# Where the queries' lengths and a rounding of gate weights stand in a one-core Perceiver block

### Which function is being tuned?

```python
mixed = silu(causal_dwconv(mixed, conv_w))          # q, k, v
q = q * rsqrt(sum(q * q, -1, keepdims=True) + EPS) * DK ** -0.5
k = k * rsqrt(sum(k * k, -1, keepdims=True) + EPS)
core = gated_delta_rule(q, k, v, g, beta)
core = core * rsqrt(mean(core * core, -1, keepdims=True) + EPS) * gate_norm_w
core = core * silu(z)
h = resid + core @ W_out
x = zrms(h, w_ln2)
...
gate_h, up_h = x @ W_gate_e, x @ W_up_e             # 8 experts, 2 taken
```

### What was edited?

The four products of the lengths move from level 5, where they wrote bank 2, to a place between the output products of batch 0 and batch 1, where they write bank 0. VectorE reads them there, ahead of the mean squares; the semaphore of the old reading goes, and the second transposes of values wait on the query heads that used bank 2. ScalarE's first rounding of gate weights moves behind the copies of level 6, and GpSimd's second remainder moves behind the two powers.

```diff
@@ gpsimd
             gate_up_lo(0)
-            gate_up_lo(1)
             for b in range(2):
                 pool.wait_ge(s["ms_done"], b + 1)
                 nc.gpsimd.tensor_tensor(s_("f", 4 * b, 4 * b + 4), ..., ALU.pow).then_inc(s["f_done"], 1)
+            gate_up_lo(1)
             gate_up_lo(2)
@@ tensor
             def value_transposes(b):
                 if b == 1:
-                    pe.wait_ge(s["n2_read"], 1)
+                    pe.wait_ge(s["aq_done"], 4)
...
-                    if b == 1 and lv == 5:
-                        pe.wait_ge(s["sq_done"], 2)
-                        pe.wait_ge(s["aq_done"], 4)
-                        lengths(bank[2], q_squares)
                     pe.wait_ge(s["t_done"], 2 * (lv - 1) + b + 1)
                     pe.wait_ge(s["xt_done"], 2 * (lv - 1) + b + 1)
...
                 last.then_inc(s["o_mm"], 1)
+                if b == 0:
+                    pe.wait_ge(s["sq_done"], 2)
+                    lengths(bank[0], q_squares)
             for h in range(4, HV):
                 project_z(h)
@@ scalar
             silu_v(1)
             silu_z(0)
-            gate_up_hi(0)
             copy_xt(6)
             keep_columns(6)
+            gate_up_hi(0)
             gate_up_hi(1)
@@ vector
-                if lv == 5:
-                    dve.wait_ge(s["n2_done"], 2)
-                    V.tensor_scalar(s_("eq"), bank[2][:, 0:HK], ...).then_inc(s["n2_read"], 1)
                 if lv in Q_HEADS:
                     query_heads(Q_HEADS[lv][1])
...
             values(1)
-            dve.wait_ge(s["n2_read"], 1)
+            dve.wait_ge(s["n2_done"], 2)
+            link(V.tensor_scalar(s_("eq"), bank[0][:, 0:HK], ...))
```

More of the change, by code:

```diff
@@ L234, in perceiver @@
             proj_bank tap0_done conv_done silu_done z_done zs_done
-            tanh_kb k_done sq_done n2_done n2_read kn_in decay_done exp_decay dt_done gram_done aw_done vT_done bv_done
+            tanh_kb k_done sq_done n2_done kn_in decay_done exp_decay dt_done gram_done aw_done vT_done bv_done
             an_T x_done t_mm t_done xt_T xt_done xx_mm zt_mm za_done zb_done o_mm osq_done ms_done f_done core_dve core_act zo_done raw_v core_T wo_hi wo_lo coreT_done
@@ L1439, in _ @@
                     taps(1, 3, (1,))
-                if lv == 5:
-                    dve.wait_ge(s["n2_done"], 2)
-                    V.tensor_scalar(s_("eq"), bank[2][:, 0:HK], P * RMS_EPS, P * RMS_EPS * RMS_EPS, ALU.mult, ALU.add).then_inc(s["n2_read"], 1)
                 if lv in Q_HEADS:
@@ L1448, in _ @@
             values(1)
-            dve.wait_ge(s["n2_read"], 1)
+            dve.wait_ge(s["n2_done"], 2)
+            link(V.tensor_scalar(s_("eq"), bank[0][:, 0:HK], P * RMS_EPS, P * RMS_EPS * RMS_EPS, ALU.mult, ALU.add))
             def mean_squares(b):
```

### Where does the old version spend its time?

How to read it: one execution, slowest core, us unless ns; L and a number is a source line. 1 busy time by engine, 2 the same in 40 slices (tenths; PEclk the granted TensorE clock), 3 DMA queues, 4 the chain that set the end, 5 groups by cost and what they waited for, 6 DMA issues and landing times.

```text
span 221.7 us, 3939 instructions
## 1 busy us (share of the span) xinstructions
PE 215.1 (97%) x1407; PEld 185.4 (84%) x1407; DVE 155.2 (70%) x342; ACT 151.5 (68%) x276; POOL 123.3 (56%) x91
## 2 busy tenths in 40 slices
PE   8999999999999999999989999989999999999994
PEld 3746888888888888889978999976999989999994
DVE  3147988887888887957887775665325579788793
ACT  3468888888888889667495775882625758677660
POOL 2149877666667669463799955550002525455431
PEclk9999999999999999999999999999999999999999
DMA  6999999999999905499000000064971678960000
GB/s 206 398 420 432 419 427 425 418 422 425 427 427 426 413 22 182 200 353 417 1 0 1 3 0 3 0 250 151 407 333 22 220 328 282 402 265 0 4 0 24
DMA packets 8532, 52.96 MB, mean 239 GB/s; under 512 B 953, under 2 KB 1217, under 8 KB 6466
## 3 DMA queue, kind: packets, MB, share of 16 engines
q1 hardware_dynamic: 8496, 52.71, 59.5%
q10 hardware_dynamic: 18, 0.01, 0.0%
HBM read 52.59 MB, written 0.13 MB: 238 GB/s over the span
## 4 chain that ended last, share of the span: by engine, by line
PE 85%; DVE 6%; ACT 4%; issue 3%; POOLq 1%; POOL 1%; DVEq 0%; ACTq 0%
PE psum L505 27%; PE psum L583 9%; PE psum L500 8%; PE psum L561 7%; PE psum L587 5%; PE psum L862 4%; PE psum L715 3%; PE psum L733 2%; PE psum L868 2%; PE psum L515 2%; PE psum L766 1%; PE psum L496 1%; PE psum L603 1%; DVE ring L1527 1%; PE psum L811 1%
## 5 line engine op out<-in xcount | busy, mean ns | idle before, releaser
L412 POOL TENSOR_TENSOR ctx_parts<-ring,ctx_parts 128x1024 fp32r<-128x1024 f32 (+1 forms) x26 | 54.8, 2129 | 21.2 <-ACT ctx_parts L940 21.2
L488 POOL TENSOR_TENSOR h_lo<-ring,h_hi 128x512 fp32r<-128x512 f32 x16 | 23.5, 1466 | 45.9 <-ACT h_hi L1182 37.9
L940 ACT ACTIVATE ctx_parts<-ring 128x1024 fp32r<-128x1024 f32 (+1 forms) x26 | 24.5, 952 | 12.6 <-PE psum L587 11.2
L505 PE MATMUL psum<-xT,late_sb 128*128 128x128 f32 x224 | 26.3, 276 | 0.1
L505 PEld LDWEIGHTS psum<-xT,late_sb 128*128 128x128 f32 x224 | 25.5, 192 | 0.3 <-DVE xT L1536 0.3
L583 PE MATMUL psum<-ctx_parts,probsT_hi 128*128 128x512 f32 x91 | 25.7, 399 | 0.0
L505 PE MATMUL psum<-late_sb,work 128*128 128x384 f32 (+1 forms) x68 | 25.5, 507 | 0.0
L1243 DVE TENSOR_REDUCE smalls<-psum 128x1 f32<-128x896 f32 x14 | 15.3, 1091 | 12.4 <-PE psum L561 6.8
L583 PEld LDWEIGHTS psum<-ctx_parts,probsT_hi 128*128 128x128 f32 x91 | 16.2, 189 | 3.1 <-issue 0.5
L1267 DVE TENSOR_TENSOR probsT_lo<-psum,probsT_hi 128x512 fp32r<-128x512 f32 (+1 forms) x26 | 15.0, 618 | 4.0 <-ACT probsT_hi L947 4.0
L505 PEld LDWEIGHTS psum<-late_sb,work 128*128 128x128 f32 x68 | 11.9, 190 | 6.5 <-issue 1.9
(11 more groups left out here) (292 smaller groups left out, 493.4 us busy)
## 6 DMA issues: line engine op xcount, KB each, us to landing
late_sb<-in_ctx_T SPq DMA_DIRECT2D x14, 896.0 KB, 11.2
ring<-in_ctx SPq DMA_DIRECT2D x14, 896.0 KB, 11.3
late_sb<-in_late SPq DMA_DIRECT2D x10, 828.0 KB, 11.5
late_sb<-in_experts SPq DMA_DIRECT2D x8, 1024.0 KB, 5.1
late_slots<-in_experts SPq DMA_DIRECT2D x8, 1024.0 KB, 7.6
early_sb<-in_early SPq DMA_DIRECT2D x1, 512.0 KB, 3.6
early_sb<-in_early SPq DMA_DIRECT2D x1, 465.0 KB, 10.0
work<-in_levels SPq DMA_DIRECT2D x1, 416.0 KB, 10.9
```

The lines of the kernel that those rows point to most:

```text
L412: nc.gpsimd.tensor_tensor(ctxNv[1][:, r % 2, at], ring[:, r, at], ctxNv[0][:, r % 2, at], ALU.subtract).then_inc(s["ctx_lo"], 1)
L488: nc.gpsimd.tensor_tensor(hT[1][:, e % 2, at, :], h32[:, at, :], hT[0][:, e % 2, at, :], ALU.subtract).then_inc(s["h_lo_done"], 1)
L505: last = nc.tensor.matmul(o, lhs(c), rhs(c), start=(c == 0), stop=(c == n - 1))
L940: nc.scalar.activation(ctxNv[0][:, r % 2, QUADS[q]], ring[:, r, QUADS[q]], ACT.Copy).then_inc(s["ctx_hi"], 1)
```

### How fast was the old version?

| | |
|---|---|
| median of 3 runs | 223.75 us |
| profiled execution, own time | 223.47 us |
| its span in the profile | 221.7 us |
| TensorE busy | 215.1 us, 97% |
| VectorE busy | 155.2 us, 70% |
| ScalarE busy | 151.5 us, 68% |
| GpSimd busy | 123.3 us, 56% |
| chain that ended last, TensorE's share | 85% |

### Faster or slower?

The edit cost 1.0% of the run time.

The changed kernel takes 225.51 us (median of 7 runs, 225.19 to 228.16) against 223.87 us for the kernel before beside it (7 runs, 223.71 to 224.22). The ratio is 1.0102, with a 95% interval of 1.0082 to 1.0123: slower by 1%, and outside the range. The medians alone give 1.0073; the ratio is higher because three of the seven runs took 226.89 to 228.16 us. The profiled execution took 225.19 us, its span is 223.4 us (221.7 before). Later runs more than 1.5% above the fastest of their kernel are left out of the ratios: three of 34 of the kernel before (228.93 to 229.42 us) and one of six of the last variant of the kernel before (228.92 us).

The account below looks back on a forecast made before the run. Bound: TensorE's own order of work and short hand-overs to ScalarE and VectorE. Returning 0.6 us in level 5 and spending 0.8 us between output batches moves the end about +0.15 us, to 223.9 us; range 223.35 to 224.4.

Parts of the forecast that it names:

- Taking the queries' squared lengths out of level 5 returns 0.6 us, at most 0.7: Level 5: the second batch's product starts at about 128.3 us, returning 0.6 us to level 6 and the first output products.
- The lengths cost 0.8 us between the output products of the two batches, net 0.15 us: Between the output batches: eight matmuls add 0.8 us on TensorE, so the end moves by about +0.15 us.
- The first batch's powers come 0.5 us earlier: First output batch: squares, mean squares and power come some 0.5 us earlier, so VectorE waits less for GpSimd's power.
- The chain goes from the last projection to the SiLU and to ScalarE's scaling of head 3: Ahead of the transposes (139.72 us): head 3 waits for the second gates' SiLU (138.69 us), however early its factor is.
- GpSimd's second remainder runs until about 142 us by its 2.4 us, well before the products that need it: Behind the powers: GpSimd's remainder takes 2.4 us, until about 142 us, well before the products that need it.

Follow-up runs that it names:

- the last variant of the kernel before: The kernel before with GpSimd's second remainder behind the powers and the third held until VectorE has scaled both batches' heads: 225.66 us, ratio 1.0067.

### Why was the prediction wrong?

The main cause of the slowdown is the move that the forecast of 223.9 us took for free: GpSimd's second remainder of the gate weights (the weights less their rounded part), put behind the two powers of the output's root mean square. It runs from 140.04 to 142.40 us, just where VectorE scales the heads of batch 1, and one scaling of 128x128 elements, read from SBUF and written to it, takes 1.72 us instead of 0.28. With that remainder put back ahead of the powers the kernel took 1.0011 times the time of before; with it held until the heads were scaled, 1.0016; with it left in place but the heads scaled from PSUM, where TensorE's products arrive, 1.0015; moved alone in the kernel before, and with the next remainder held back, it cost 1.0067.

Point by point:

- *Taking the queries' squared lengths out of level 5 returns 0.6 us, at most 0.7.* Right within 0.1 us. Less the 0.37 us by which the changed trace is late before the change begins, the second batch's product begins 0.68 us earlier in the chain (128.74 us, where 129.05 stood) and ends 0.55 us earlier, and the products Z behind level 6 begin 0.54 us earlier.
- *The lengths cost 0.8 us between the output products of the two batches, net 0.15 us.* The mechanism is right, the size a little low. The lengths take 0.79 us there, but the output products, cut in two, take 1.05 + 1.00 us for 1.94, so 0.90 us is spent for 0.54 returned. The last projection of gates z ends 0.35 us late, and the kernel with the remainder held until the heads were scaled measures 0.36 us (1.0016, with 1.0001 to 1.0032 as its interval).
- *The first batch's powers come 0.5 us earlier.* Half right. After the same correction the squares are done 0.54 us earlier, but VectorE has to wait for the lengths (until 136.63 us) and turn them into their term before the mean squares, and the powers begin at 137.79 us, only 0.25 us earlier.
- *The chain goes from the last projection to the SiLU and to ScalarE's scaling of head 3.* It did in the kernel before, and again with the remainder held until the heads were scaled. In the changed kernel it leaves at the SiLU for VectorE's gated output and scaling of batch 1, which had been done in time before.
- *GpSimd's second remainder runs until about 142 us by its 2.4 us, well before the products that need it.* Here is the step that failed. The end was about right (142.40 us), and no product waited. The forecast asked only who waits for the remainder's result, and not whom the remainder holds up while it runs: that term was put at nothing. The second transposes of the scaled heads begin 1.12 us late by the trace: 0.35 us of that are the lengths', 0.77 us the wait. The transposes, arriving at an idle TensorE, then take 0.66 us in the chain for 0.44. Together 0.35 + 0.77 + 0.22 = 1.34 us, against the 1.35 us by which the output projection begins late in the chain.

The timed ratio is larger than that trace, 1.0102, because three of the seven runs took 226.9 to 228.2 us. With the third remainder held back as well, five runs lay between 224.80 and 225.73 us (1.0054). A second wait, for the third remainder, would account for the long runs: in the profiled run that remainder began only 0.02 us after VectorE's last scaling had begun. That they had one wasn't seen, and their cause stays open.

The Trainium skill, in "SBUF — State Buffer", section "Who interferes with whom", says that VectorE and GpSimd share one pair of ports, that a `tensor_scalar` in a two-port mode takes that pair, and that whichever issues first keeps it for its whole instruction while the other "fully blocks". The traces agree: the scaling took 1.72 us and ended at 142.49 us, right behind the remainder (142.40 us); the mode itself is not seen in a trace. The same section leaves an instruction with at most one SBUF input, outside those modes, free of it, and "VectorE: DVE Perf Modes" in the Trainium skill, section "Mode 2×_2P — use both read ports for one tensor", wants an SBUF source for the mode; from PSUM three scalings took 0.87 us under the same remainder.

### What carries over to other kernels?

When work on GpSimd moves, look not only at who needs its result but at what VectorE does in the 2 us in which it will run: here a scaling from SBUF to SBUF on the critical chain waited for it to end, and the profile booked the wait as VectorE's busy time. Such a wait is found by a form whose duration jumps (0.28 to 1.72 us), not by an idle gap with a releaser. If the order can't be had otherwise, a semaphore that holds GpSimd until the scaling is done, or a source in PSUM, took the wait away here.

Not every pair waits. In the kernel before, VectorE scaled three heads of batch 0 in 0.28 us each, from 138.81 us on, while GpSimd's powers of 128x4 elements ran beside them (137.67 to 139.68 us), and in the loop over the context rows its scalings of 128x1 elements took 0.27 us under GpSimd's subtractions of 128x1024. So the forms have to be looked at, not the engines alone.

### What did the hardware show beside that?

Moved alone in the kernel before, the same remainder cost 5 us and not 1.2, as the third one slipped in behind it before VectorE had finished; TensorE, idle for 3.19 us, was then granted 0.66 of its clock over the next 5 us. With the third held back, TensorE idled for 1.10 us and the clock stayed at 1.00.

Also small operations with two inputs in SBUF can wait: in the changed kernel with the remainder put back ahead of the powers, VectorE's mean square of 128x4 elements, both of whose inputs lie in SBUF, took 0.88 us instead of 0.16, ending as the remainder did at 138.4 us. In the kernel before, a subtraction of 128x1024 elements with two SBUF inputs, begun at 21.64 us under a GpSimd operation that ended at 22.67 us, took 2.11 us where the median of its line is 1.24. That agrees with the section "Who interferes with whom" of the Trainium skill's "SBUF — State Buffer", by which an operation of VectorE with two SBUF inputs contends with a GpSimd operation that reads SBUF.
